# Centred rows for router and FFN, maxima inside the rows, square score tiles in an attention and mixture-of-experts kernel

### What does this kernel compute?

```python
B, S, E, HEADS, SPARSITY = 2, 1024, 128, 16, 4      # experts 8, top 2, DFF 256
def _layernorm(x, axis=-1, eps=1e-05):
    m = jnp.mean(x, axis=axis, keepdims=True)
    v = jnp.var(x, axis=axis, keepdims=True)
    return (x - m) / jnp.sqrt(v + eps)

# attention
upper = j > i
mask = upper | upper & ((j - i) % SPARSITY != 0)    # causal
scores = jnp.einsum('bqhd,bkhd->bhqk', q, k) * d ** (-0.5)
attn = softmax(where(mask, -inf, scores))
s = (attn @ v) @ out_proj_w.T + out_proj_b

# feed-forward
probs = softmax(xf @ Wr)
k_vals, k_ids = lax.top_k(probs, K)
k_w = k_vals / sum(k_vals)                           # ce: weights by expert
def step(acc, params):
    wg, wu, wd, ce = params
    h = relu(xf @ wg) * (xf @ wu)
    return (acc + ce[:, None] * (h @ wd), None)

xn = _layernorm(x)
s = attention(xn)
g = silu(ffn(xn))
x = x + s * g
```

### What does the change do?

- A new first transfer brings the core's own rows already turned (feature by token) together with the router's weights. A matmul N0 with `centre` (1 - 1/E on the diagonal, -1/E off it) subtracts each token's mean, and ScalarE copies the result to `centred`.
- The router's logits, the gate products and the scaled rows for the up products use `centred` in place of the normalised `own`. The missing factor 1/sqrt(var + eps) comes in later: the difference of the two best logits is multiplied by it before the exponential, and the weights are divided by var + eps.
- The last group's maxima are copied by ScalarE and VectorE straight into `rows`, whose layout for that group is changed to make room; `adder`, `m_added` and their matmuls go.
- The scores of units B and their mask are computed in 64x64 tiles instead of 64x128, with twice as many matmuls of the same number of columns.
- WARMING goes from 44 to 9, the transfers have a new order, and so have the lists of all engines.

```diff
-WARMING = 44
+WARMING = 9
...
-    T0 L Q G1 G2 G3 G4 T1 G6 K0 C T2 G7 V1 S3 K1 S2 G0 V0 U6 U7 A0.0 A0.1 S0 S1 U5 A0.2 A0.3 G5 U4 A0.4 A0.5 U2
-    U3 A1.0 A1.1 M0 U1 D7 A1.2 A1.3 D6 U0 D1 A1.4 A1.5 B0.0 D2 A2.0 A2.1 D5 D4 M1 A2.2 A2.3 D0 D3 A2.4 A2.5 B0.1
-    B0.2 O B0.3 A3.0 P0.0 B0.4 A3.1 B1.0 M2 P0.1 P0.2 A3.2 B1.1 B1.2 P0.3 P0.4 A3.3 B1.3 B1.4 P1.0 P1.1 A3.4
-    B2.0 B2.1 P1.2 A3.5 P1.3 P1.4 B2.2 B2.3 P2.0 P2.1 P2.2 M3 R1 B2.4 B3.0 P2.3 P2.4 B3.1 B3.2 P3.0 P3.1 B3.3
-    B3.4 R2 R3.0 P3.2 P3.3 P3.4 X0 R3.1 J0 X1 J1""".split()
+    N0 L G0 G1 T0 Q G3 G2 G4 G5 T1 G6 C T2 K0 S1 K1 V1 S2 S0 V0 G7 U2 U3 A0.0 A0.1 S3 U1 A0.2 A0.3 D2 U0 A0.4
+    A0.5 U6 U5 A1.0 A1.1 M0 U4 A1.2 A1.3 D3 U7 A1.4 A1.5 D6 D1 A2.0 A2.1 D4 O D5 M1 A2.2 A2.3 D0 D7 A2.4 B0.0
+    A2.5 B0.1 A3.0 B0.2 P0.0 B0.3 A3.1 B0.4 M2 P0.1 P0.2 B1.0 A3.2 B1.1 P0.3 P0.4 B1.2 A3.3 B1.3 P1.0 P1.1 B1.4
+    A3.4 B2.0 P1.2 B2.1 A3.5 P1.3 P1.4 B2.2 B2.3 P2.0 M3 B2.4 P2.1 P2.2 P2.3 P2.4 B3.0 B3.1 R1 R2 B3.2 P3.0 P3.1
+    B3.3 B3.4 R3.0 P3.2 X0 P3.3 P3.4 R3.1 J0 X1 J1""".split()
...
-    stat0 fine0 norm0 stat1 step step stat2 step step step fine1 step norm1 step fine2 step step step step step
-    step step step restq lowq rest0 low0 rest1 low1 A0.0 A0.1 A0.2 A0.3 A0.4 A0.5 m0 A1.0 A1.1 A1.2 A1.3 A1.4
-    A1.5 m1 A2.0 A2.1 A2.2 A2.3 A2.4 A2.5 o m2 A3.0 A3.1 z1 A3.2 A3.3 A3.4 A3.5 m3 R1 z2 R2 R3.0 z3 Y0 R3.1 Y1
-    J0 J1""".split()
+    clear stat0 step step fine0 step norm0 step step stat1 step step step stat2 step fine1 step norm1 fine2 step
+    step step step step restq rest0 lowq low0 rest1 low1 A0.0 A0.1 A0.2 A0.3 A0.4 A0.5 m0 A1.0 A1.1 A1.2 A1.3
+    A1.4 A1.5 A2.0 m1 A2.1 o A2.2 A2.3 A2.4 A2.5 A3.0 m2 A3.1 A3.2 A3.3 z1 A3.4 A3.5 m3 c3 z2 R1 z3 R2 R3.0 Y0
+    R3.1 Y1 J0 J1""".split()
...
-    root0 own highq root1 root2 G1 G2 G3 e G4 t0 norm high0 midq t1 G6 C G7 mid0 S3 high1 V1 S2 G0 mid1 V0 U6 U7
-    S0 S1 U5 G5 U4 U2 M0 U3 U1 U0 B0.0 M1 Z B0.1 B0.2 B0.3 B0.4 M2 B1.0 B1.1 B1.2 B1.3 B1.4 B2.0 B2.1 W1 B2.2
-    B2.3 M3 B2.4 B3.0 W2 B3.1 B3.2 W3.0 B3.3 B3.4 W3.1""".split()
+    N root0 own G0 root1 e G1 highq root2 G3 G2 G4 norm t0 G5 C t1 midq high0 G6 S1 mid0 high1 S2 V1 S0 V0 mid1
+    U2 G7 S3 U1 U3 U0 U6 U5 U7 U4 M0 M1 Z B0.0 B0.1 B0.2 B0.3 M2 B0.4 B1.0 B1.1 B1.2 B1.3 B1.4 B2.0 B2.1 W1 B2.2
+    B2.3 B2.4 M3 W2 B3.0 B3.1 B3.2 W3.0 B3.3 B3.4 W3.1""".split()
...
-    hq dq h0 d0 S3 h1 d1 S2 H6 S1 H7 S0 H4 H5 H2 H1 H0 H3""".split()
+    hq h0 dq d0 S1 h1 S0 d1 H2 S2 S3 H1 H3 H0 H5 H6 H4 H7""".split()
...
+        turned_sb = sb("turned_sb", [P, TOK + EXPERTS])
+        x_own, w_router = turned_sb[:, 0:TOK], turned_sb[:, TOK:]
+        centred = sb("centred", [P, TOK])
+        centre = sb("centre", [P, P])
+        keys_sb = sb("keys_sb", [P, 2 * E + 2])
         w_k, w_q = keys_sb[:, 0:E], keys_sb[:, E:2 * E]
         b_q, b_k = keys_sb[:, 2 * E:2 * E + 1], keys_sb[:, 2 * E + 1:2 * E + 2]
-        w_router = keys_sb[:, 2 * E + 2:]
...
+        def last_maxima(r):
+            return rows[64 * r:64 * r + FIRST, LAST_PAIRS, 0:TOK].rearrange("q h (b v) -> q h b v", b=4)
+
+        def turned_maxima(r):
+            return ps[64 * r:64 * r + FIRST, BANKS["M3"][0], 0:TOK].bitcast(BF16)\
+                .rearrange("q (b h v) -> q h b v", b=4, h=2)
...
-            sp.dma_start(x_sb[:, PARTS[0], :], x_own_in).then_inc(x_loaded[0], 16)
-            sp.dma_start(keys_sb[:, :], keys_in).then_inc(keys_loaded, 16)
...
+            def spread_apart(pair, done):
+                first = 64 * (pair % 2) + pair // 2
+                for r in range(2):
+                    sp.dma_start(rows[64 * r + FIRST:64 * (r + 1), pair, :], terms[first + 32 * r:first + 32 * r + 29:4, :, :])\
+                      .then_inc(done, 16)
+
+            sp.dma_start(turned_sb[:, :], turned_in).then_inc(turned_loaded, 16)
+            sp.dma_start(x_sb[:, PARTS[0], :], x_own_in).then_inc(x_loaded[0], 16)
             two(w_gate, gates_loaded, w_g, 0)
-            for i in (1, 2):
-                sp.dma_start(x_sb[:, PARTS[i], :], x_rest_in[i - 1]).then_inc(x_loaded[i], 16)
+            sp.dma_start(keys_sb[:, :], keys_in).then_inc(keys_loaded, 16)
+            sp.dma_start(x_sb[:, PARTS[1], :], x_rest_in[0]).then_inc(x_loaded[1], 16)
             two(w_gate, gates_loaded, w_g, 1)
+            sp.dma_start(x_sb[:, PARTS[2], :], x_rest_in[1]).then_inc(x_loaded[2], 16)
+            two(w_gate, gates_loaded, w_g, 2)
             sp.dma_start(values_sb[:, :], values_in).then_inc(values_loaded, 16)
-            for i in (2, 3):
-                two(w_gate, gates_loaded, w_g, i)
+            two(w_gate, gates_loaded, w_g, 3)
...
+            for pair in (4, 5):
+                spread(pair, slice(0, TOK + S), rows_loaded[2])
+            for pair in (6, 7):
+                spread_apart(pair, rows_loaded[LAST])
...
             nc.gpsimd.memset(ident_h[:, :], 0.0)
+            nc.gpsimd.memset(centre[:, :], -1.0 / E)
             nc.gpsimd.memset(ident[:, :], 0.0).then_inc(pool_step, 1)
             pool.wait_ge(pool_step, 1)
-            for m in (ident_h, ident):
-                made = nc.gpsimd.affine_select(out=m[:, :], in_=m[:, :], compare_op=ALU.not_equal, fill=1.0, base=0,
-                                               pattern=[[-1, P]], channel_multiplier=1)
-            made.then_inc(ident_ready, 1)
-            pool.wait_ge(ident_ready, 1)
-            nc.gpsimd.memset(rows[96:P, :, TOK:].bitcast(F32), ONES_PAIR).then_inc(ones_ready, 1)
+            for m, fill, done in ((ident_h, 1.0, ident_ready), (centre, 1.0 - 1.0 / E, centre_ready), (ident, 1.0, ident_ready)):
+                nc.gpsimd.affine_select(out=m[:, :], in_=m[:, :], compare_op=ALU.not_equal, fill=fill, base=0,
+                                        pattern=[[-1, P]], channel_multiplier=1).then_inc(done, 1)
+            pool.wait_ge(ident_ready, 2)
+            nc.gpsimd.memset(rows[96:P, 0:PAIRS - 2, TOK:].bitcast(F32), ONES_PAIR)
+            nc.gpsimd.memset(rows[64:96, LAST_PAIRS, TOK:].bitcast(F32), ONES_PAIR)
+            nc.gpsimd.memset(rows[0:FIRST, :, TOK:].bitcast(F32), ONES_PAIR).then_inc(ones_ready, 1)
...
-                                            own.unsqueeze(1).to_broadcast([P, 2, TOK]), ALU.mult)\
+                                            centred[:, :].unsqueeze(1).to_broadcast([P, 2, TOK]), ALU.mult)\
...
+                elif what == "N":
+                    act.wait_ge(centred_done, 1)
+                    nc.scalar.activation(centred[:, :], ps[:, BANKS["N0"][0], 0:TOK], ACT.Copy).then_inc(centred_ready, 1)
...
-                        nc.scalar.activation(m_added[:, :, :].rearrange("r h (b v) -> r h b v", b=4),
-                                             ps[:, BANKS[what][0], 0:TOK].bitcast(BF16)
-                                             .rearrange("r (b h v) -> r h b v", b=4, h=2), ACT.Copy)\
-                          .then_inc(small_copied, 1)
+                        nc.scalar.activation(last_maxima(0), turned_maxima(0), ACT.Copy).then_inc(maxima_copied, 1)
...
+                if i == 0:
+                    nc.vector.scalar_tensor_tensor(out=var_eps[:, :], in0=mv[:, at, 1], scalar=EPS,
+                                                   in1=rank[:, EXPERTS - 1:EXPERTS].to_broadcast([P, TILES]),
+                                                   op0=ALU.add, op1=ALU.mult)
...
+                nc.vector.tensor_tensor(rs[:, 8, :], cut, stat[:, 3, PARTS[0]], ALU.mult).then_inc(second_cut, 1)
...
-                then(nc.vector.scalar_tensor_tensor(out=rs[:, 6, :], in0=rs[:, 3, :], scalar=1.0,
-                                                    in1=rank[:, EXPERTS - 1:EXPERTS].to_broadcast([P, TILES]),
+                then(nc.vector.scalar_tensor_tensor(out=rs[:, 6, :], in0=rs[:, 3, :], scalar=1.0, in1=var_eps[:, :],
...
+                elif what == "c3":
+                    dve.wait_ge(turned, count(PE_ORDER, "CM", "M3"))
+                    nc.vector.tensor_copy(last_maxima(1), turned_maxima(1)).then_inc(maxima_copied, 1)
...
+                if kind == "N":
+                    pe.wait_ge(centre_ready, 1)
+                    pe.wait_ge(turned_loaded, 16)
+                    nc.tensor.matmul(ps[:, bank, 0:TOK], centre[:, :], x_own, start=True, stop=True).then_inc(centred_done, 1)
...
-                        pe.wait_ge(own_ready, 1)
-                        weights, moving, done = w_g, own, gate_done
+                        pe.wait_ge(centred_ready, 1)
+                        weights, moving, done = w_g, centred[:, :], gate_done
...
-                    for h in range(2):
-                        for r in range(2):
-                            side = slice(*(A_ROWS if g == LAST else B_ROWS)[r])
-                            start = h * each
-                            for n, piece in enumerate(pieces):
-                                kb = piece[0]
-                                nc.tensor.matmul(ps[:, bank + r, start:start + width(piece)],
```

(110 more changed lines are left out.)

24 lines of the change are left out of this document (8 added, 16 removed).

### Where does the old version spend its time?

The page is one execution under the profiler, slowest core; times in us unless marked ns, Lnnn a source line. Parts: engine busy times, 40 slices in busy tenths (PEclk is TensorE's granted clock), DMA queues, the critical chain, the costliest instruction groups (busy, mean ns, idle before and its releaser), DMA issues.

```text
span 78.6 us, 2207 instructions; the slowest of 8 cores (70.6 to 78.6 us)
## 1 busy us (share of the span) xinstructions
PE 71.6 (91%) x891; PEld 49.8 (63%) x891; DVE 47.2 (60%) x139; ACT 41.5 (53%) x73; POOL 27.1 (34%) x37
## 2 busy tenths in 40 slices
PE   0997999999999999999999999899999999999630
PEld 0996868587967477576765665734654757788310
DVE  4854998453337679657469576947663807306460
ACT  6021488896966542250322013787877678887100
POOL 5999900046586799946093000000000000000000
PEclk9999998888888888888888888888888888888887
DMA  0959899600505959910000000000000000000002
GB/s 2 158 168 259 283 332 298 251 8 0 150 0 161 222 233 297 248 57 14 1 0 0 0 1 2 9 0 0 11 1 0 8 0 8 0 0 8 0 5 62
DMA packets 3901, 6.40 MB, mean 81 GB/s; under 512 B 628, under 2 KB 2036, under 8 KB 3892
## 3 DMA queue, kind: packets, MB, share of 16 engines
q1 hardware_dynamic: 3748, 6.21, 28.7%
q10 hardware_dynamic: 144, 0.07, 0.3%
HBM read 4.15 MB, written 0.13 MB: 55 GB/s over the span
## 4 chain that ended last, share of the span: by engine, by line
PE 80%; DMA 7%; DVE 6%; SPq 2%; issue 1%; ACT 1%; DVEq 0%
PE ps L941 20%; PE ps L1074 14%; PE ps L972 12%; PE ps L991 9%; PE ps L1029 8%; DMA x_sb<-x_rest_in 7%; PE ps L915 3%; PE ps L999 3%; PE ps L906 2%; PE ps L1087 2%; DVE bn L636 2%; PE ps L1046 2%; PE ps L962 1%; PE ps L1054 1%; PE ps L897 1%
## 5 line engine op out<-in xcount | busy, mean ns | idle before, releaser
L779 DVE TENSOR_REDUCE mx<-ps 128x2 f32<-128x1024 f32 (+1 forms) x18 | 18.0, 1043 | 8.5 <-PE ps L999 5.0
L589 ACT ACTIVATE probs<-ps 128x896 f32<-128x896 f32 (+2 forms) x20 | 17.8, 936 | 5.1 <-PE ps L1054 5.1
L476 POOL TENSOR_TENSOR gate<-gate,up_sb 128x256 f32<-128x256 f32 x16 | 11.1, 723 | 3.8 <-ACT up_sb L544 3.8
L1074 PE MATMUL ps<-probs,v_all 128*9 128x128 f32 (+7 forms) x288 | 11.6, 303 | 0.0
L972 PE MATMUL ps<-gate,w_d 128*128 128x256 f32 x32 | 9.9, 451 | 0.0
L941 PE MATMUL ps<-weighed,w_u 128*128 128x256 f32 x32 | 9.7, 444 | 0.0
L783 DVE TENSOR_REDUCE mx<-ps 128x1 f32<-128x512 f32 (+1 forms) x12 | 6.7, 597 | 4.2 <-PE ps L999 3.0
L941 PE MATMUL ps<-own_t,w_g 128*128 128x256 f32 x32 | 9.0, 418 | 0.1
L991 PE MATMUL ps<-rows 64*64 64x512 bf16 (+1 forms) x96 | 9.0, 399 | 0.0
L544 ACT ACTIVATE up_sb<-ps 128x512 f32<-128x512 f32 x8 | 4.8, 594 | 6.8 <-PE ps L941 6.8
L972 PEld LDWEIGHTS ps<-gate,w_d 128*128 128x128 f32 x32 | 6.7, 221 | 2.5 <-issue 1.5
(11 more groups left out here) (119 smaller groups left out, 89.6 us busy)
## 6 DMA issues: line engine op xcount, KB each, us to landing
rows<-terms SPq DMA_DIRECT2D x6, 240.0 KB, 5.9
w_g<-w_gate SPq DMA_DIRECT2D x4, 256.0 KB, 6.4
w_u<-w_up SPq DMA_DIRECT2D x4, 256.0 KB, 7.9
w_d<-w_down SPq DMA_DIRECT2D x2, 512.0 KB, 7.4
x_sb<-x_rest_in SPq DMA_DIRECT2D x2, 192.0 KB, 5.2
rows<-terms SPq DMA_DIRECT2D x2, 144.0 KB, 2.4
end_sb<-end_in SPq DMA_DIRECT2D x1, 193.0 KB, 5.5
rows<-terms SPq DMA_DIRECT2D x2, 96.0 KB, 2.1
```

What stands on the lines that cost most here:

```text
L476: nc.gpsimd.tensor_tensor(hid[:, e, half], gate[:, e, half], up_sb[:, (n - 1) % 3, half], ALU.mult)\
L589: nc.scalar.activation(probs[:, n % PROBS, :, 0:cols], ps[:, bank:bank + 2, 0:cols], ACT.Exp, scale=SCALE).then_inc(exp_done, 1)
L779: nc.vector.tensor_reduce(mx[:, g % 2, :, pb, piece], ps[:, bank:bank + 2, 0:keys], X, ALU.max)\
L1074: last = nc.tensor.matmul(at[head * SLOT:head * SLOT + VW, first:end], v_all[:, kb, g * G + head, :], probs[:, (nth - 1) % PROBS, r, h * e ...
```

### How long did it take before?

| | before |
|---|---|
| time, median of 2 | 81.0 us (80.96 to 81.03) |
| the profiled execution's own time | 80.65 us |
| its span on the slowest core, core 7 | 78.6 us |
| spans of cores 0, 1, 4, 5 | 70.6 to 73.1 us, granted clock 0.994 to 1.000 |
| spans of cores 2, 3, 6, 7 | 78.2 to 78.6 us, granted clock 0.837 to 0.842 |
| busy: PE, PEld, DVE, ACT, POOL | 91%, 63%, 60%, 53%, 34% |
| chain that ended last | PE 80%, DMA 7%, DVE 6% |

### What was predicted before the run?

TensorE was taken to bound the kernel, so early useful matmuls and fewer late ones count. Sum: 81.0 - 0.8 (earlier start) - 1.2 (adding matmuls) - 0.8 (square tiles) = 78.2; forecast 78.3 us, range 76.3 to 80.7.

### Did it help?

Run time went down by 4.1%.

| | before | changed |
|---|---|---|
| median | 80.81 us (80.56 to 81.11, 10 runs) | 77.79 us (76.92 to 81.55, 12 runs) |
| ratio | | 0.9589, 95% interval 0.9539 to 0.9639 |
| profiled execution | 80.65 us | 78.45 us |
| spans of its eight cores | 70.6 to 78.6 us | 71.3 to 76.4 us |
| granted clock of its cores | 0.994 to 1.000 on four, 0.837 to 0.842 on four | 0.986 to 0.995 on all |

The kernel is 4.1% faster. The highest of its times, 81.55 us, is an execution in which the four cores of one die were granted 0.836 to 0.888; the others were granted 0.976 or more on every core.

What follows compares the result with a forecast made beforehand.

Steps and rivals of the forecast that it cites:

- the clock granted to the slow cores should stay near 0.84: Slow cores throughout the kernel: the change was expected to leave their granted clock as it was, with no term in the sum.
- Gate products start sooner: Experts' first products: centred rows from the host let them start 2 us sooner, near 6.3 us; 0.8 us counted as saved.
- half speed: First experts' products after only nine fillers: may run at the lower clock level and take twice as long, about 1 us later on.
- Adding matmuls: Last group: the matmuls that add its maxima go, 1.5% of the chain over 78.6 us, 1.2 us saved.
- Square tiles: Turns from A units to B units: one tile shape saves about 0.1 us at each of some ten, 0.8 us counted.
- The forecast's way to the other side: B units: doubled loads and matmuls cost 0.1 us in each of 20, plus cold TensorE: 82.8 us; over 2% slower: 0.09.

### Why was the prediction right in its number and wrong in its cause?

The forecast was 78.3 us in 76.3 to 80.7, and 77.8 us was measured. The direction and the size came, but not by the terms that were summed: the number was luck.

**The step that failed is "the clock granted to the slow cores should stay near 0.84".** In the kernel before, four to eight cores lose a fifth of TensorE's clock near 12 us and never get it back: in its profile four cores were granted 0.84 and needed 78.2 to 78.6 us, while the other four, at 0.994 to 1.000, needed 70.6 to 73.1. The kernel's time is that of the slow ones. In the profile of the changed kernel every core is granted 0.98 or more and the longest needs 76.4 us. This is the main cause of the gain, and it was shown with one number: the kernel before with nine filler matmuls in place of 44, and nothing else changed, kept a clock of 0.98 to 1.00 on all cores and took 76.6 us, a ratio of 0.950 against 0.959 for the whole change. The kernel before with all its fillers, but with TensorE left idle for 1.26 us near 10 us because one transpose stands ahead of two experts' products in its list, kept the clock too and took 75.3 us, 0.933.

**Gate products start sooner: 0.8 us forecast as a gain, in fact a loss.** Centred rows were to let the experts' first products start 2 us sooner, near 6.3 us. They did start sooner: at 5.60 to 7.24 us on the eight cores, against 8.34 or later. But after nine fillers two experts took 3.76 and 3.78 us on the shortest and the slowest core, twice the full-speed 1.9. This half speed was named in the forecast and sized too small, since on four cores it lasted into the later experts (four took 5.02 to 5.45 us there, 3.62 on the others). At one high clock the first score unit of the attention (A) started at 21.71 us before (core 0) and at 23.18 and 27.16 us after (cores 3 and 0), 1.5 and 5.4 us later. About 1 us of that is no loss, as eight experts' gate products stand ahead of it in the changed list and seven before (one takes 1.03 us); the start lost about 0.4 to 4.4 us. The fillers are a part of it: with the 44 put back the changed kernel took 76.4 us (0.944), 1.2 us less. Even then the first A unit started at 24.10 to 25.34 us. On core 2 of that run the centring product and the wait for its copy (0.65 and 0.54 us) came on top, and the own rows had still to be turned and waited for (0.56 us), later than before.

**Adding matmuls: 1.2 us forecast, 0.7 measured.** With the matmuls that add the last group's maxima left out of the kernel before, it took 80.03 us against 80.75. Of the 0.8 us of them ahead of the last stage's long P unit only 0.3 came through, because the chain then waits for ScalarE's exponentials; the 0.4 us behind it came through whole.

**Square tiles: 0.8 us forecast as a gain, 0.9 us measured as a loss.** Square score tiles alone, with the loop order that goes with them, took 81.55 us against 80.65. About 0.1 us was to be saved at each change from an A unit to a unit with the maxima in it (B), and there it was saved (0.24 us for 0.34). But gaps of about 0.6 us without a named releaser came into B and P units: the four cores that have them need 79.1 to 79.5 us, two without them 78.4 and 78.6, like the kernel before (78.1 to 78.8). So even there nothing was gained that shows. What makes the gaps stays open. The forecast's way to the other side was 0.1 us more in each of 20 units for the doubled matmuls; that did not come, and a few long gaps came in its place. In the changed kernel the turn from a P unit to a score unit also stays: a B unit of 448 columns takes 0.35 us right behind P and 0.20 behind A, at the high clock. Both kernels ran on the same chip with their slowest cores at the same lower granted clock, so the clock has little part in it.

**So at one clock the change loses.** The forecast terms sum to 2.8 us gained. With nine fillers in both, and the clock kept on all cores, the kernel before has a ratio of 0.950 and the changed one 0.959 (the 95% intervals, 0.946 to 0.954 and 0.954 to 0.964, just meet). With 44 in both and the clock kept, it is 0.933 with the pause and 0.944 for the changed kernel, and these intervals lie apart. So beside its fillers the change costs about 0.7 to 0.9 us where it was to gain 2.8. Cores at a high clock have a median span of 74.4 us in the profile after and 71.1 before, a loss of about 3, of which the nine fillers are 1.2. The granted clock gives back 7 us or more on the cores that had lost it (78.2 to 78.6 us at 0.84, 70.6 to 71.5 on three of those that kept it). Less the 3 us lost, and with a wider spread between the cores (the slowest needs 75.0 to 76.4 us in the executions with a high clock throughout), that leaves the 3.0 us measured. This last sum is an estimate from spans, not a run.

What stays open is why nine fillers or a pause keep the clock, and which other part of the change does so. With the 44 fillers put back it stayed at 0.98 or more in the profiled execution (76.4 us), and with the pause of half a microsecond near 10 us also filled it stayed there (76.0 us), though that kernel still had waits of 0.4 and 0.2 us. In each series one execution was much longer: 80.85 us with cores 6 and 7 at 0.840 and 0.845, and 82.44 us with cores 2 and 3 at 0.831 and cores 0 and 1 at 0.916 and 0.920. The changed kernel itself had one such execution, 81.55 us. Keeping the clock is thus not certain in these kernels, while with nine fillers, or with the pause, the kernel before kept its time within 0.7 us in all four executions of each.

### What carries over to other kernels?

Read the granted clock of each core before summing durations: when the slowest cores are those with a lower clock, ask first what brings the clock down and whether the change moves it, because that can be worth more than all the work it removes. Test a count of filler matmuls by itself, and a short pause in the first dense stretch too; a busy share of 100% on TensorE is no aim. A speedup of a change with many parts does not show that its parts are good: here the colder start cost time inside a faster kernel, and square tiles cost time when they were put into the kernel before alone.

### What did the runs show of the hardware?

In the kernel before, the granted clock fell on some cores near 12 us, after TensorE had run densely at full speed from 8.3 us on; other cores kept it. Between 8 and 12 us cores 1 and 2 differ mainly by a short wait. The table by stage (columns as above), first of core 1, then of core 2:

```profile
8.00:12.00 4.00, 3.47 (x17) 2.60 (x17) 3.67 (x24) 2.34 (x7) 1.73 (x3) 1.00 1.06 319
13.00:14.00 1.00, 1.00 (x7) 0.72 (x5) 0.86 (x7) 0.99 (x3) 0.00 (x0) 1.00 0.88 262
...
8.00:12.00 4.00, 4.00 (x19) 3.29 (x19) 3.71 (x24) 3.03 (x9) 1.74 (x3) 1.00 1.00 280
13.00:14.00 1.00, 1.00 (x6) 0.61 (x4) 0.86 (x7) 1.00 (x4) 0.00 (x0) 0.81 1.14 340
```

Core 1 waited 0.53 us for a router step and core 5 about 1.2 us for w_g and 0.6 for the router between 8 and 13 us, by chance of the transfers. They kept the clock, and so did cores 0 and 4, which were as busy as core 2 (4.00 of 4 us). The other pairs, 2 with 3 and 6 with 7, had no such wait (3.85 to 4.00) and fell together. The clock goes by such pairs in other executions too: in one of the kernel before cores 0 and 1 were granted 0.993 and 1.000 and the rest 0.831 to 0.843, in another cores 2 and 3 had 0.995 and 0.981 and the rest 0.829 to 0.843, and in the one of 80.85 us of the changed kernel with 44 fillers only cores 6 and 7 were low, at 0.840 and 0.845. What sets these executions apart was not traced. That a wait on one core of a pair is what saved both is read from one profile and was not tried by itself.

On the cores that lost it the granted clock reads 0.81 from 13 us to near the end. The Trainium skill, page "TensorE: Matmul & The Clock Gate", section "Part 1: The HAM clock gate", names 13/16 of the clock as a limit on the peak current for a whole die once three of its cores run dense matmuls. The value agrees with the traces. The rest agrees in part only: two cores of each die fell in the first profile and two did not, and with the 1.26 us pause near 10 us TensorE of the slowest core was busy seven tenths or more of every slice from 13 us to the last stage, all eight cores do the same work, and none fell.

The two levels of the ordinary clock do not show in the granted clock: it reads 1.00 while two experts take 3.78 us and also while they take 1.89. One must compare the lengths of equal matmuls.
